# Cross attention on one core: contexts in pairs, mask blocks among projection products, the sums' chain one step later

## The edit

Contexts of units y-2 and y-1 are written one behind the other in even units y from 2 to 240, except where y has remainder 12 of 16; elsewhere one context stands as before, and units without a context have the projection's early half directly behind the fourth score. In units with remainder 2 of 4 this half stands ahead of the two contexts. The split of a tile's 12 products becomes 4 early and 8 late in even units, 6 and 6 in odd ones, 5 and 7 next to the exception. The tile of every unit with remainder 1 of 4 goes into the context's bank, waits for `normed` and must be emptied ahead of the contexts. A mask block stands behind the third product of the early half. `finish_sums` moves behind the next unit's first two maxima from group 2 on. V gets a fifth buffer, the low half of Q and K tiles a single one. Tiles in the context's bank are emptied ahead of the seed. Of the output rows 0 to 3, VectorE adds the bias to 0 and 2 (before: 0 and 1), GpSimd to 1 and 3.

```diff
-SS, PS, CS, VS, WS = 3, 3, 4, 4, 2
+SS, PS, CS, VS, WS = 3, 3, 4, 5, 2
-    BIASED = (None, None, 2, 1)
+    BIASED = (None, 1, None, 1)
-        self.second_bank = [tile for tile, n in self.no.items() if n % 2 and n < 10]
+        self.first_second = [tile for tile, n in self.no.items() if n % 2 and n < 10]
+        self.second_bank = self.first_second + [
+            tile for y, tile in self.at.items() if y > 0 and y % NC == 1 and self.paired(y + 1)]
+    def paired(self, y):
+        return 0 < y <= UNITS - UPS and y % 2 == 0 and y % UPS != 12
+    def contexts(self, y):
+        if self.paired(y):
+            return (y - 2, y - 1)
+        return (y - 1,) if 0 <= y - 1 < UNITS and not self.paired(y + 1) else ()
+    def begun(self, y):
+        return 4 if self.paired(y) else 6 if self.paired(y + 1) else 5
-        qk_lo = sb("qk_lo", [P, 2, L], FP32R)
+        qk_lo = sb("qk_lo", [P, L], FP32R)
+        def lo_half(i):
+            return (qk_lo[:, :], v[:, VS - 2].bitcast(FP32R))[hi_place(i)[0]]
...
@@ ScalarE, in the loop over y and the two waves @@
+                    tile = PLAN.tile(y - 1)
+                    wanted = wave == 0 and tile and tile[0] != "O" and not PLAN.by_vector(tile)
+                    sooner = wanted and y > 0 and tile in PLAN.second_bank
+                    if sooner:
+                        evacuate(tile)
                     if 0 <= y + 1 < UNITS and not (wave and y + 1 >= LAST_SEEDS):
                         seed(y + 1, wave)
-                    tile = PLAN.tile(y - 1)
-                    if wave == 0 and tile and tile[0] != "O" and not PLAN.by_vector(tile):
+                    if wanted and not sooner:
                         evacuate(tile)
...
@@ VectorE @@
-                    if n < 2:
+                    if n % 2 == 0:
...
                 if i >= 2:
-                    dve.wait_ge(lo_kept[i % 2], FULL * (i // 2))
+                    dve.wait_ge(lo_kept[hi_place(i)[0]], FULL * hi_place(i)[1])
...
+            def finished_later(g):
+                return 2 <= g < LATE_SPLITS + 2
...
                 row_max(y, 0)
                 row_max(y, 1)
                 before = PLAN.sums(y - 1)
-                if before and LATE_SPLITS <= before[1] < LATE_SPLITS + 2:
+                if before and finished_later(before[1]):
                     finish_sums(before[1])
...
@@ TensorE: context(u) @@
+                    if g and PLAN.tile(u + 1) in PLAN.second_bank:
+                        bank_free(PLAN.tile(u + 1))
...
@@ TensorE: projection(tile, half, cut=None, rest=False) @@
+                if half == 0 and not rest:
+                    if PLAN.before(tile):
+                        bank_free(PLAN.before(tile))
+                    if y > 0 and tile in PLAN.second_bank:
+                        pe.wait_ge(normed, y // NC)
...
-                middle = len(parts) // 2 - len(parts) // 12
-                for m in range(*((0, middle) if half == 0 else (middle, len(parts)))):
+                first, last = (0, begun) if half == 0 else (begun, len(parts))
+                if cut:
+                    first, last = (cut, begun) if rest else (0, cut)
+                for m in range(first, last):
...
@@ TensorE, in the loop over y @@
-                if 0 <= y - 1 < UNITS - 2:
-                    context(y - 1)
-                if PLAN.mask(y):
+                tile = PLAN.tile(y)
+                sooner = tile and y > 0 and (
+                    PLAN.paired(y) and y % NC == 2 or not PLAN.contexts(y))
+                if sooner and PLAN.mask(y):
+                    projection(tile, 0, 3)
+                    turn_mask(*PLAN.mask(y)[1:])
+                    projection(tile, 0, 3, True)
+                elif sooner:
+                    projection(tile, 0)
+                for u in PLAN.contexts(y):
+                    if u < UNITS - 2:
+                        context(u)
+                if PLAN.mask(y) and not sooner:
                     turn_mask(*PLAN.mask(y)[1:])
...
-                if PLAN.tile(y):
-                    projection(PLAN.tile(y), 0)
+                if tile and not sooner:
+                    projection(tile, 0)
```

More of the change, by code:

```diff
@@ L431, in keep_halves @@
                 sp.wait_ge(lo_out, i + 1)
-                sp.dma_start(kept[1], qk_lo[:, i % 2].bitcast(FP32)).then_inc(
-                    lo_kept[i % 2], FULL)
+                sp.dma_start(kept[1], lo_half(i).bitcast(FP32)).then_inc(
+                    lo_kept[hi_place(i)[0]], FULL)
             def stack(kind, g):
@@ L439, in stack @@
                 sp.wait_ge(hi_kept[hi_place(i)[0]], FULL * (hi_place(i)[1] + 1))
-                sp.wait_ge(lo_kept[i % 2], FULL * (i // 2 + 1))
+                sp.wait_ge(lo_kept[hi_place(i)[0]], FULL * (hi_place(i)[1] + 1))
                 dst, done = (q_stack, q_stacked) if kind == "Q" else (k_stack, k_stacked)
@@ L745, in evacuate @@
                     m = seq * NC + n
-                    if m == VS - 1:
+                    if m == VS - 2:
                         act.wait_ge(hi_kept[1], FULL * MADE // 2)
+                        act.wait_ge(lo_kept[1], FULL * MADE // 2)
                         act.wait_ge(lo_out, MADE)
@@ L901, in bias_output @@
                 dve.wait_ge(proj_done, PLAN.no[tile] + 1)
-                nc.vector.tensor_tensor(proj_bank[:, 0], proj_bank[:, 0], bo_all[:, :],
+                nc.vector.tensor_tensor(bank(tile), bank(tile), bo_all[:, :],
                                         ALU.add).then_inc(o_biased, 1)
@@ L909, in finish_tile @@
                     m = PLAN.o[tile]
-                    if n < 2:
-                        dve.wait_ge(o_biased, 2 * seq + n + 1)
+                    if n % 2 == 0:
+                        dve.wait_ge(o_biased, 2 * seq + n // 2 + 1)
                         dve.wait_ge(rows_loaded[n], FULL * (seq + 1))
@@ L914, in finish_tile @@
                         dve.wait_ge(proj_done, PLAN.no[tile] + 1)
-                        dve.wait_ge(row_biased, 2 * seq + n - 1)
-                    nc.vector.tensor_tensor(rows[:, n], proj_bank[:, 0], rows[:, n],
+                        dve.wait_ge(row_biased, 2 * seq + n // 2 + 1)
+                    nc.vector.tensor_tensor(rows[:, n], bank(tile), rows[:, n],
                                             ALU.add).then_inc(o_out, 1)
@@ L925, in finish_tile @@
                     dve.wait_ge(lo_out, i)
-                    nc.vector.tensor_scalar(qk_hi[:, :], proj_bank[:, 0], b_, None,
+                    nc.vector.tensor_scalar(qk_hi[:, :], bank(tile), b_, None,
                                             ALU.add).then_inc(hi_out, 1)
@@ L929, in finish_tile @@
                 if i >= 2:
-                    dve.wait_ge(lo_kept[i % 2], FULL * (i // 2))
+                    dve.wait_ge(lo_kept[hi_place(i)[0]], FULL * hi_place(i)[1])
                 nc.vector.scalar_tensor_tensor(
-                    out=qk_lo[:, i % 2], in0=bank(tile), scalar=b_, in1=hi_half(i).bitcast(FP32),
+                    out=lo_half(i), in0=bank(tile), scalar=b_, in1=hi_half(i).bitcast(FP32),
                     op0=ALU.add, op1=ALU.subtract).then_inc(lo_out, 1)
@@ L1034, in _ @@
                 ring_wanted = PLAN.sums(y) or PLAN.mask(y)
-                if tile and tile[0] == "O" and tile[2] < 2:
+                if tile and tile[0] == "O" and tile[2] % 2 == 0:
                     bias_output(tile)
@@ L1065, in _ @@
                         finish_last_sums()
-                    elif not LATE_SPLITS <= g < LATE_SPLITS + 2:
+                    elif not finished_later(g):
                         finish_sums(g)
@@ L1170, in shifted_scores, with bank_free @@
                 mm.then_inc(scored, 1)
+            def bank_free(tile):
+                if tile[0] in "QK":
+                    pe.wait_ge(lo_out, PLAN.qk[tile] + 1)
+                else:
+                    pe.wait_ge(v_out if tile[0] == "V" else o_out,
+                               (PLAN.v if tile[0] == "V" else PLAN.o)[tile] + 1)
             def context(u):
@@ L1176, in context @@
                 if kc == 0:
-                    pe.wait_ge(*((normed, g) if g else (v_out, PLAN.v[PLAN.second_bank[-1]] + 1)))
+                    pe.wait_ge(*((normed, g) if g else (v_out, PLAN.v[PLAN.first_second[-1]] + 1)))
+                    if g and PLAN.tile(u + 1) in PLAN.second_bank:
+                        bank_free(PLAN.tile(u + 1))
                 if g % NG == 0:
@@ L1224, in weight_here, with projection @@
                 pe.wait_ge(w_loaded[i % WS][part], FULL * ((i - MADE) // WS + 1))
-            def projection(tile, half):
+            def projection(tile, half, cut=None, rest=False):
                 kind, seq, n = tile
                 cols = slice(n * P, (n + 1) * P)
-                if half == 0:
-                    b = PLAN.before(tile)
-                    if b:
-                        if b[0] in "QK":
-                            pe.wait_ge(lo_out, PLAN.qk[b] + 1)
-                        else:
```

(10 more changed lines are left out.)

## The program it belongs to

```python
Q, K, V = x @ Wq.T + bq, c @ Wk.T + bk, c @ Wv.T + bv      # split into 16 heads
scores = einsum('bhqd,bhkd->bhqk', Q, K) / sqrt(32)
scores = where(mask == 0, -1e9, scores)                     # mask: 512 x 512 per sequence
out = (softmax(scores) @ V) @ Wo.T + bo + x
return (out - mean) / sqrt(var + 1e-5) * ln_g + ln_b
```

## Where the time went without the edit

| | us |
|---|---|
| median of three runs | 1649.05 |
| lowest and highest of them | 1645.4, 1649.42 |
| the profiled execution's own time | 1650.03 |
| its span in the profile | 1648.2 |
| TensorE busy | 1606.8 |
| GpSimd busy | 1388.5 |
| ScalarE busy | 1342.2 |
| VectorE busy | 1173.1 |

### Its profile

One profiled execution on the slowest core, in us unless ns is written; L12 is line 12 of the kernel. 1 busy time (PEld: TensorE's weight loads), 2 busy tenths in 40 slices (PEclk: granted clock), 3 DMA queues, 4 the chain that ended last, 5 costly groups with the idle time before them and its releaser, 6 DMA issues.

```text
span 1648.2 us, 25804 instructions
## 1 busy us (share of the span) xinstructions
PE 1606.8 (97%) x7989; PEld 1031.2 (63%) x7989; DVE 1173.1 (71%) x2870; ACT 1342.2 (81%) x1550; POOL 1388.5 (84%) x865
## 2 busy tenths in 40 slices
PE   8799999999999999999999999999999999999988
PEld 6546666666666666666666666666666666666643
DVE  5557777767767677776767777776776767777776
ACT  4478898887988888888887988888798888989773
POOL 2477899898998989899898988989899898989875
PEclk8899999999999999999999999999999999999988
DMA  8777686775866767686775857677586776768412
GB/s 275 249 204 221 161 241 184 218 212 164 249 187 213 212 177 229 168 253 179 211 225 167 256 157 235 192 210 220 161 242 190 218 218 169 236 168 242 120 46 71
DMA packets 198537, 327.60 MB, mean 199 GB/s; under 512 B 39296, under 2 KB 41344, under 8 KB 198400
## 3 DMA queue, kind: packets, MB, share of 16 engines
q1 hardware_dynamic: 198400, 325.94, 68.8%
HBM read 236.72 MB, written 89.13 MB: 198 GB/s over the span
## 4 chain that ended last, share of the span: by engine, by line
PE 83%; DMA 6%; ACT 3%; DVE 3%; issue 2%; POOL 2%; SPq 0%; POOLq 0%; ACTq 0%; DVEq 0%
PE proj_bank L1283 40%; PE ctx_bank L1182 13%; PE exp_banks L1166 13%; PE ring L1150 13%; DMA stack_scratch<-qk_hi 5%; PE ring L1203 3%; ACT probs L737 1%; PE ring L1212 1%; ACT qk_hi L762 1%; DVE ring L887 1%; DVE qk_lo L931 1%; POOL total L575 1%; DMA x_raw<-xT_dram 0%; DMA q_stack<-stack_scratch 0%; ACT rows L768 0%
## 5 line engine op out<-in xcount | busy, mean ns | idle before, releaser
L887 DVE CUSTOM_DVE_ANT_0 ring<-ring,bias 128x512 f32<-128x512 f32 x1024 | 690.0, 710 | 320.1 <-PE ring L1150 319.2
L737 ACT ACTIVATE probs<-exp_banks 128x1024 f32<-128x1024 f32 x512 | 524.1, 1024 | 206.3 <-PE exp_banks L1166 203.6
L711 ACT CAST exp_banks<-biasT 128x1024 f32<-128x1024 bf16 x507 | 515.6, 1017 | 23.2 <-ACT probs L737 0.4
L1150 PE MATMUL ring<-k_stack,q_stack 96*128 96x512 f32 x1024 | 332.8, 402 | 5.1 <-DMA q_stack<-stack_scratch 2.4
L1166 PE MATMUL exp_banks<-q_stack,k_stack 98*128 98x512 f32 x1024 | 328.0, 402 | 4.0 <-DVE exp_banks L978 2.3
L583 POOL TENSOR_TENSOR total<-total,probs 128x1024 f32<-128x1024 f32 x124 | 294.6, 2399 | 9.4 <-POOL total L575 0.4
L575 POOL TENSOR_TENSOR total<-total,probs 128x2048 f32<-128x2048 f32 x62 | 285.9, 4611 | 8.9
L575 POOL TENSOR_TENSOR total<-probs 128x2048 f32<-128x2048 f32 x62 | 285.5, 4605 | 0.1
L1182 PE MATMUL ctx_bank<-probs,v 128*32 128x512 f32 x2048 | 274.8, 609 | 3.1 <-DVE recipT L959 3.1
L1150 PEld LDWEIGHTS ring<-k_stack,q_stack 96*128 96x128 f32 x1024 | 195.2, 191 | 64.2 <-DVE maxes L887 14.9
L1166 PEld LDWEIGHTS exp_banks<-q_stack,k_stack 98*128 98x128 f32 x1024 | 193.4, 190 | 58.4 <-issue 8.0
(11 more groups left out here) (168 smaller groups left out, 2323.4 us busy)
## 6 DMA issues: line engine op xcount, KB each, us to landing
w_tile<-w_scratch SPq DMA_DIRECT2D x240, 256.0 KB, 3.5
k_stack<-stack_scratch SPq DMA_DIRECT2D x192, 256.0 KB, 4.7
q_stack<-stack_scratch SPq DMA_DIRECT2D x192, 256.0 KB, 6.7
stack_scratch<-qk_lo SPq DMA_DIRECT2D x128, 256.0 KB, 2.9
stack_scratch<-qk_hi SPq DMA_DIRECT2D x124, 256.0 KB, 2.6
c_raw<-cT_dram SPq DMA_DIRECT2D x64, 256.0 KB, 3.4
x_raw<-xT_dram SPq DMA_DIRECT2D x64, 256.0 KB, 4.8
rows<-x_dram SPq DMA_DIRECT2D x64, 256.0 KB, 5.0
```

What stands on the lines that cost most here:

```text
L711: nc.scalar.copy(exp_banks[:, 2 - 2 * wave:4 - 2 * wave, :], biasT[:, kc:kc + 1, :].to_broadcast([P, 2, L])).then_inc(seeded, 1)
L737: nc.scalar.activation(probs[:, u % PS, 2 - 2 * wave:4 - 2 * wave, :], exp_banks[:, 2 - 2 * wave:4 - 2 * wave, :], ACT.Exp).then_inc(exps, 1)
L887: nc.vector.tensor_tensor_reduce(out=ring[:, n % 2], in0=ring[:, n % 2], in1=bias[:, c], scale=1.0, scalar=LOWEST, op0=ALU.subtract, op1=A ...
L1150: nc.tensor.matmul(ring[:, n % 2], q_stack[0:3 * D, at, c * P:(c + 1) * P], k_stack[0:3 * D, at, :], start=True, stop=True).then_inc(ring_ ...
```

## Forecast, written ahead of the run

TensorE, busy 97% of the span, was taken as the bound. -33.6 - 8 + 25 + 18 + 6 + 5 = +12.4 on the profiled 1650.03 gave 1662.4, less 1.0 for the median 1661 us; range 1630 to 1674.

## Timing with the edit

The edit cost 0.71% of the run time.

The changed kernel takes **1658.84 us** (median of 4 runs, 1656.8 to 1660.19) against 1649.24 (1645.4 to 1651.7) for the kernel before in the same session: 1.0071 times as long, with a 95% interval of 1.0052 to 1.009. It is slower, by 9.6 us; forecast was 1661. The profiled execution took 1659.56, its span is 1657.6 (before 1648.2).

The account below looks back on a forecast made before the run.

Parts of the forecast that it names:

- one entry and exit saved per pair: TensorE's narrow products: each of 105 context pairs saves one entry and exit of 0.32 us, 33.6 us in all.
- old waits gone: TensorE's waits on VectorE in the score bank's row: between 0 and 14.9 us could go, 8 taken.
- the sums' chain in units 4g+1: TensorE waits for the late normalised context in 57 odd units, 0.38 or 0.61 each with weights: 25 us.
- units 9 and 10: Unit 10's second and later scores wait for late maxima, 0.76 and 0.51, 14 times: 18 us, low end 10.
- mask between products, its bank free: A mask block between products costs 0.10 more than after a context, in 60 units: 6 us, low end 1.
- last units: Units with remainder 3 and 7: projection waits for an output row's addition, 0.18 with weights, 28 times: 5 us.
- The faster rival: Units 9 and 10 do not delay TensorE and half the chain's wait is hidden: 1625 us, chance 0.27.
- The weights after a wait: TensorE: the first product after a wait also shows its weight load, 0.10 more each time.
- the row with 0.73: Old trace: a pair of products after a wait takes 0.73 against 0.63 without, taken as exposed weights.
- the rival by which the weights would be loaded ahead of the wait: Same time: 113 waits without their 0.10, 11 us less, 1650; with old waits worth all of 14.9, chance 0.17.
- The clock: Much slower rival: new waits halve TensorE's clock, 1.4 us each, 57 of them 80 us, 1740; chance 0.03.
- Priced at nothing: Late ScalarE rounding, delayed seed, single low half, SyncE's order, exchanged bias rows and fifth V buffer: no cost.

Follow-up runs that it names:

- the later mask: Mask block behind the fifth product of six, not the third, added to kernels with the chain directly behind the turned sums and other work reordered: 1656.87 or 1631.05 us.
- the chain first: Changed kernel with the sums' chain again directly behind the turned sums, ahead of the next unit's first maxima, pairs kept: 1643.39 us, ratio 0.9989; near 1625 was expected.
- without the first: Changed kernel with the high half of unit 8's tile made by ScalarE instead of VectorE: 1660.01 us, ratio 1.01; unit 10 is 7.29 long.
- without the second: Changed kernel with GpSimd's last-row deviation moved from unit 9 to behind its additions in unit 10: 1653.18 us, ratio 1.0044; unit 10 is 6.77 long.
- without both: Changed kernel with ScalarE making unit 8's high half and GpSimd's deviation behind its additions in unit 10: 1645.92 us, ratio 1.0003; unit 10 is 6.13 long.
- the queues moved: The chain first, with GpSimd, VectorE and ScalarE work reordered and unit 13's input loads put behind the maxima's store in unit 14: 1632.92 us, ratio 0.9914.
- the queues moved and the later mask: The kernel with the queues moved, plus the mask block one product before the end of the early half: 1631.05 us, ratio 0.9906.
- the loads back: The kernel with the queues moved, but the four input loads stand in unit 13 again, ahead of the maxima's store: 1652.01 us, ratio 1.0027.
- the chain first, the queues eased and the later mask: The chain first, with unit 8's split ahead, unit 9's deviation later, unit 13's low half behind the mask copy, and the later mask: 1656.87 us, ratio 1.0066.

## Afterwards

### Why the prediction was right, and where not

The sign and the forecast held; the terms did not all. Measured values are lengths of units against the same unit where it has no wait: 5.08 for unit 9, and for unit 5, which has the same work; 5.38 and 5.15 for units 1 and 13, with the later mask; 6.12 for unit 10, that of unit 6. They are counted in the 14 sequences from unit 16 to 240; the prediction's counts take in what the first sequence has of them.

| step of the prediction | predicted | measured |
|---|---|---|
| one entry and exit saved per pair | -33.6 | 98 x 0.33 = -32.3 |
| old waits gone | -8 | 14 x 0.83 = -11.6 |
| the sums' chain in units 4g+1 | +25 | 0.38 in 5 and 9, 0.37 in 1, 0.60 in 13: 14 x 1.73 = +24.2 |
| units 9 and 10 | +18 | 14 x 1.17 = +16.4 |
| mask between products, its bank free | +6 | 56 x 0.11 = +6.2 |
| further waits in units 14 and 15, most of them at the mask | not priced | 14 x 0.38 = +5.3 |
| last units | +5 | 28 x 0.10 = +2.8 |
| ahead of unit 16 and behind unit 240 | not apart | -2.3 |

The mask's 0.11 is 5.38 less 5.08 (unit 1 with the later mask, unit 9), less the 0.19 after a context. The 0.38 is 6.65 against 6.12 and the mask's 0.29, and 5.65 against 5.51.

- **The saving and the chain's wait: right.** The pass ends 3.89 into the unit and TensorE starts at 3.99, both as worked out, in an order that the tail of the old kernel already had the earlier trace rows. The faster rival needed an end before 3.7.
- **The weights after a wait: right in kind.** In unit 121 the first spacing behind the wait is 0.30 (820.33 to 820.63) against 0.23, 0.07 where 0.10 was taken. The loads of these two products:

```profile
820.30 0.19 PEld L1319 LDWEIGHTS ctx_bank<-c_hi,w_tile 128*128 128x128 f32 x1 [0.53 <-issue]
820.41 0.19 PEld L1319 LDWEIGHTS ctx_bank<-c_lo,w_tile 128*128 128x128 f32 x1
```

The Trainium skill (TensorE: Matmul & The Clock Gate, Step-by-step: what each phase is for) has weight loads pulled ahead of running products. The trace agrees for the second load, which begins 0.22 ahead of its product; the first waited with its product and begins only 0.03 ahead of it, as the row with 0.73 had suggested. So the rival by which the weights would be loaded ahead of the wait is not borne out.
- **Old waits: the size was off.** The step took the middle between 0 and 14.9. Units 5, 9 and 13 of the old kernel are on average 0.24, 0.24 and 0.35 longer than units with the same work and no wait, 0.83 in a sequence: the lengths of the units would have given the term without a guess. Unit 5's is back with the chain first (5.33 against 5.08), so the chain's wait hid it rather than the change removing it. The row was the wrong one, too. Only unit 5's wait is at a score bank; in units 9 and 13 the projection's first product comes late. Its row in the old kernel's list of waits, most of it covered by running products, is

```profile
PEld proj_bank L1283 <- DVE qk_lo L931: 95.0, 115, 1.7
```

- **Units 9 and 10: right in place and nearly in size.** 0.66 and 0.39 stand against the 0.76 and 0.51 of the sum; the 0.12 ahead of the contexts was not named. The runs add that the two waits overlap: without the first nothing is gained, without the second 0.52, without both 1.16.
- **The mask's step failed in part.** It priced the block as if its bank were free, from a row where a context stood ahead of it. In units 14 and 15 the block comes 0.40 after the product before it (759.60 to 760.00), not 0.23, because the third maximum, whose bank it needs, is read out until 759.85. In unit 15, moved to the end of the early half, it follows at 0.23, in the kernel with the queues moved and the later mask:

```profile
847.71 0.39 PE L1331 MATMUL proj_bank<-wv_hi,c_lo 128*128 128x512 f32 x1
847.94 0.40 PE L1257 MATMUL ring<-ident_bf,bias 128*128 128x128 bf16 x4
848.15 0.48 PE L1331 MATMUL proj_bank<-wv_lo,c_hi 128*128 128x512 f32 x1
```

- **Last units: the size was off.** No wait for the output row's addition appears, only the 0.10 of the weights.
- **The clock: right for this change.** Waits of 0.3 to 0.7 us in some 70 units left it at 1.00. The Trainium skill (TensorE: Matmul & The Clock Gate, A second HAM failure mode: psum-queue depth-cycling) tells of a kernel whose clock swings under short, frequent waits; this trace shows no such swing from 160 to 1550 us.
- **Priced at nothing.** SyncE's order was called the same, and for the change as it stood that held. But it was the next limit: a prediction of what removing the chain's wait would bring needed SyncE's queue and GpSimd's, and the expectation of 1625 had neither.

That the forecast came within 2 us of the time is in part luck, as the errors cancel. The measured terms of the 14 sequences sum to 11.0 us, against 11.7 measured; with the 2.3 outside them that is 8.7, against 9.4 in the span and 12.4 predicted. Where the other 0.7 are is not settled.

Why unit 10 stays at 6.51 with the queues moved can be read from that kernel's trace, in unit 186, which begins at 1200.88:

```profile
1204.14 0.75 DVE L956 TENSOR_SCALAR qk_hi<-ctx_bank,bk_s 128x512 fp32r<-128x512 f32 x1 [0.47 <-issue]
1204.92 0.75 DVE L961 SCALAR_TENSOR_TENSOR qk_lo<-ctx_bank,bk_s,qk_hi 128x512 fp32r<-128x512 f32 x1
...
1205.82 1.92 PE L1227 MATMUL ctx_bank<-probs,v 128*32 128x512 f32 x16 [0.61 <-DVE qk_lo L961]
```

The contexts wait for their bank, which VectorE empties, and start 0.14 to 0.15 after its second pass in all 14 sequences. Where a pass of these two is late, it starts 0.08 to 0.10 after the store of the tile before, from the same single buffer, has landed (here at 1204.06). No run took this wait away.

### What to carry to other kernels

On an engine with no slack, a saving that is a fixed price per switch is easy to read off a timeline and holds; what it is worth is set by the tightest of the queues that feed the engine, so follow each queue to the point where it is waited for before counting the saving. When two chains start at one event and end at one engine, undoing one of them can show nothing, or a part: undo both before calling either harmless. A small transfer on which the next stage waits belongs ahead of the large ones on its queue, even if they are issued a unit earlier and nobody waits for them.

### What the runs showed of the hardware

With the loads back, TensorE's longest stops did lower its clock, which the change's own waits had not. The stretches of that kernel around unit 128 (columns as in the earlier trace rows):

```profile
856.90:859.30 2.40, 0.47 (x3) 0.03 (x2) 0.42 (x1) 1.39 (x3) 2.26 (x2) 1.00 0.10 24
859.30:863.50 4.20, 4.20 (x13) 3.29 (x14) 1.41 (x4) 2.63 (x3) 4.20 (x4) 0.66 0.99 259
```

After a stop of 1.93 us (to 859.28) the granted clock falls to a mean of 0.66 of 2.4 GHz, so part of the stretch was at the lower level of 1.2; unit 128 takes 8.76 us against 7.19 in most other sequences. In one more of the 14 sequences the first unit is as long (8.70), behind a last unit of 7.98. There a stop of some 2 us cost 1.5 more behind it. The other stops of this kernel's middle, 1.68 us and less, left the clock at 1.00; with the chain first, the queues eased and the later mask, stops of 1.89 and 1.64 were followed by a fall too, and one of 1.62 was not.
